# A two-layer transformer block on one core: the second layer's attention pipelined one stage deeper

**Profiler page.** One profiled execution on the slowest core, in us unless ns is written; L12 is line 12 of the kernel. 1 busy time (PEld: TensorE's weight loads), 2 busy tenths in 40 slices (PEclk: granted clock), 3 DMA queues, 4 the chain that ended last, 5 costly groups with the idle time before them and its releaser, 6 DMA issues.

```text
span 638.2 us, 11912 instructions
## 1 busy us (share of the span) xinstructions
PE 558.7 (88%) x4254; PEld 466.6 (73%) x4254; DVE 464.0 (73%) x988; ACT 293.3 (46%) x558; POOL 170.3 (27%) x303
## 2 busy tenths in 40 slices
PE   3678798999999999999888667899898989899987
PEld 2567687888888888888767445687777777777786
DVE  3798978778788787887988657784848584848454
ACT  4675444445454554545645352516252625343322
POOL 3674423344334343442442002011010101010000
PEclk9899889999999999999999895989899998989799
DMA  8900100000000000001413000000000000000000
GB/s 291 342 2 11 57 1 2 1 1 1 2 0 0 0 0 0 0 0 51 137 47 91 1 1 2 1 9 2 10 1 9 3 9 2 1 10 2 9 9 9
DMA packets 17053, 17.92 MB, mean 28 GB/s; under 512 B 2800, under 2 KB 14192, under 8 KB 17008
## 3 DMA queue, kind: packets, MB, share of 16 engines
q1 hardware_dynamic: 16576, 16.73, 8.4%
q10 hardware_dynamic: 432, 0.59, 0.3%
HBM read 16.27 MB, written 1.05 MB: 27 GB/s over the span
## 4 chain that ended last, share of the span: by engine, by line
PE 50%; DVE 29%; issue 10%; POOL 6%; ACT 4%; DMA 1%; DVEq 0%; SPq 0%; POOLq 0%; ACTq 0%
PE bank L1542 9%; PE bank L1548 9%; PE bank L1543 8%; PE bank L1544 8%; DVE Mx L1199 4%; POOL rs L460 3%; PE bank L1642 3%; PE bank L1814 3%; PE bank L1797 2%; PE bank L1673 2%; PE bank L1609 2%; DVE Ks L1059 2%; DVE ss L1027 1%; PE bank L1620 1%; DVE rsum L1071 1%
## 5 line engine op out<-in xcount | busy, mean ns | idle before, releaser
L460 POOL TENSOR_TENSOR rs<-rs,neg_half 128x4 f32<-128x4 f32 x64 | 65.5, 1023 | 5.0
L427 POOL TENSOR_TENSOR var<-mv,eps 128x1 f32<-128x1 f32 x32 | 6.3, 195 | 203.6 <-DVE mv L1252 192.5
L1542 PE MATMUL bank<-W1h,xfT 128*128 128x352 f32 (+1 forms) x144 | 55.1, 382 | 2.1 <-DVE QKT L1291 1.1
L721 ACT ACTIVATE V<-bank 128x512 f32<-128x512 f32 x64 | 38.4, 602 | 36.7 <-PE bank L1797 36.0
L470 POOL TENSOR_TENSOR Pr<-Pr,rinv 128x512 f32<-128x512 f32 x32 | 34.2, 1070 | 64.7 <-DVE rinv L1074 64.7
L1543 PE MATMUL bank<-W1l,xfT 128*128 128x352 f32 (+1 forms) x144 | 49.9, 347 | 0.0
L1544 PE MATMUL bank<-W1h,xfT 128*128 128x352 f32 (+1 forms) x144 | 49.6, 345 | 0.0
L1199 DVE TENSOR_REDUCE Mx<-bank 128x4 f32<-128x512 f32 x64 | 42.3, 683 | 8.4 <-PE bank L1782 8.4
L636 ACT ACTIVATE Pr<-Pr 128x512 f32<-128x512 f32 x32 | 20.2, 632 | 60.4 <-DVE Pr L1049 60.4
L458 POOL TENSOR_TENSOR rs<-ss,p_eps 128x4 f32<-128x4 f32 x64 | 12.8, 200 | 114.5 <-DVE ss L1027 114.5
L1542 PE MATMUL bank<-Woh,OTh 128*128 128x256 f32 x128 | 38.6, 301 | 2.3 <-DVE OTl L1065 2.3
(11 more groups left out here) (211 smaller groups left out, 1682.2 us busy)
## 6 DMA issues: line engine op xcount, KB each, us to landing
W1raw<-in_Wq SPq DMA_DIRECT2D x9, 256.0 KB, 6.0
Woraw<-in_Wo SPq DMA_DIRECT2D x4, 512.0 KB
W1raw<-in_e_gate SPq DMA_DIRECT2D x8, 176.0 KB, 2.5
W1raw<-in_e_up SPq DMA_DIRECT2D x8, 176.0 KB, 3.1
stage<-in_WuT SPq DMA_DIRECT2D x1, 1024.0 KB
stage<-in_WgT SPq DMA_DIRECT2D x1, 1024.0 KB
stage<-in_WdT SPq DMA_DIRECT2D x1, 1024.0 KB
out_x<-X SPq DMA_DIRECT2D x8, 128.0 KB, 1.7
```

Source lines behind the costliest of these rows:

```text
L460: e.tensor_tensor(rs[:, cols], rs[:, cols], neg_half[:, cols], ALU.pow).then_inc(rs_done, 1)
L721: e.activation(E2[:, j % 4, :], s_banks[j % 2][:, :], ACT.Exp, scale=float(D1) ** -0.5)\
L1542: e.matmul(out, lh, rh, start=start, stop=False)
```

**Old kernel.**

| | before |
|---|---|
| median of 3 runs | 641.84 us |
| the profiled execution: its own time | 640.07 us |
| its span in the profile | 638.2 us |
| TensorE matmul busy | 558.7 us (88%) |
| VectorE busy | 464.0 us (73%) |
| ScalarE busy | 293.3 us (46%) |
| GpSimd busy | 170.3 us (27%) |
| mean granted TensorE clock | 0.949 |

**Task.**

```python
# layer 1, cut; x (8, 128, 256), ctx (8, 128, 128), 32 heads of 8
q = (layernorm(x) @ Wq).reshape(b, n, 32, 8)
k, v = jnp.split(ctx @ Wkv, 2, axis=-1)              # reshaped like q
q, k = apply_axial_rope(q, pos), apply_axial_rope(k, pos)
w = jax.nn.softmax(jnp.einsum('bqhd,bkhd->bhqk', q, k) * scale, axis=-1)
attn = jnp.einsum('bhqk,bkhd->bqhd', w, v).reshape(b, n, 256)
x = x + jnp.tanh(g_xattn[1]) * (attn @ Wout + bout)
h = layernorm(x)                                     # experts: E = 8, F = 176, top 2
logits = h @ gate_w.T                                # w_te: softmax weights of the two largest
g, u = jnp.einsum('td,edf->tef', h, w_gate), jnp.einsum('td,edf->tef', h, w_up)
out = jnp.einsum('tef,efd->td', silu(g) * u * w_te[:, :, None], w_down)
x = x + jnp.tanh(g_ffn[1]) * out
```

**Change tried.** Step i of layer 1 now pairs the shifted scores of batch i with the scores of batch i+1, the projection of batch i+2, the context of batch i+3 and the experts of batch i-1. The packed queries (SQ), the turned keys (KT1) and the saved values (Vn) have two buffers each, by the parity of the batch. Scores of batch 1 and later all go through one bank (`sb_bank`), shifted scores through the other (`sa_bank`), group after group; the first half of the transposition back uses m2. The routing logits are no longer matmuls of their own: their eight columns stand behind the first gate chunk's weights, in the same matmuls, and `winners` reads them from there. `attn_norm` goes by halves, `hidden` is split into `gate_act` and `hidden`, `rope` into `rope` and `rope_sum`. `between_layers` also holds the scores of batch 1, spread, and the projection of batch 2. All orders are rewritten; those of TensorE and the step of VectorE are shown, ScalarE's and GpSimd's follow them.

```diff
-        SQ, SK = (front[:, n * BANK:(n + 1) * BANK].bitcast(F16).rearrange("p (h s d) -> p h s d", h=H1, s=4)
-                  for n in (2, 3))
-        QT1, KT1, QT2 = (front[:, n * BANK:(n + 1) * BANK].bitcast(F16).rearrange("p (t q) -> p t q", q=P)
-                         for n in (4, 5, 6))
-        On = front[:, 7 * BANK:7 * BANK + D]
-        Va = (Qs[:, :, :].rearrange("p h d -> p (h d)").rearrange("p (h c) -> p h c", c=32), Vb[:, :, :])
+        SQ = tuple(front[:, n * BANK:(n + 1) * BANK].bitcast(F16).rearrange("p (h s d) -> p h s d", h=H1, s=4)
+                   for n in (2, 3))
+        SK = front[:, 4 * BANK:5 * BANK].bitcast(F16).rearrange("p (h s d) -> p h s d", h=H1, s=4)
+        QT1, QT2 = (front[:, n * BANK:(n + 1) * BANK].bitcast(F16).rearrange("p (t q) -> p t q", q=P)
+                    for n in (5, 7))
+        KT1 = tuple(k.bitcast(F16).rearrange("p (t q) -> p t q", q=P)
+                    for k in (front[:, 6 * BANK:7 * BANK], KTr[:, 1, :]))
+        Va = tuple(v[:, :, :].rearrange("p h d -> p (h d)").rearrange("p (h c) -> p h c", c=32) for v in (Qs, Ks))
...
-        def max_banks(b):
-
-            return (m1, m2) if is_step(b, 0) else s_banks
+        def score_place(b, k):
+
+            if b == 0:
+                return k, s_banks[k % 2]
+            return k ^ 2, sb_bank
...
-                step(i, i < B, True, i < B - 1)
+                step(i, i < B, i + 1 < B, i + 2 < B, i + 3 < B)
...
             def c_stack(b):

                 r3 = rot.rearrange("p (s h d) -> p s h d", s=2, d=D1)
                 e.wait_ge(rope_done, b + 1)
-                wait_ge(e, t2_done, b)
+                wait_ge(e, t2_done, b - 1)
+                wait_ge(e, t1_done, b)
                 two = [P, H1, 2, D1]
-                e.activation(SQ[:, :, 0:2, :], r3[:, 0].unsqueeze(2).to_broadcast(two), ACT.Copy).then_inc(stack_hi, 1)
+                e.activation(SQ[b % 2][:, :, 0:2, :], r3[:, 0].unsqueeze(2).to_broadcast(two), ACT.Copy).then_inc(stack_hi, 1)
                 e.activation(SK[:, :, 0:3:2, :], r3[:, 1].unsqueeze(2).to_broadcast(two), ACT.Copy)\
                  .then_inc(stack_hi, 1)

             def t1k_save(b):
                 e.wait_ge(t1_done, b + 1)
-                wait_ge(e, st_done, SG * b)
-                e.activation(KT1.rearrange("p t q -> p (t q)"), m2[:, :].bitcast(F16), ACT.Copy)\
+                wait_ge(e, st_done, SG * (b - 1))
+                e.activation(KT1[b % 2].rearrange("p t q -> p (t q)"), m2[:, :].bitcast(F16), ACT.Copy)\
                  .then_inc(t1k_saved, 1)

             def exp_group(b, j):
                 e.wait_ge(st_done, SG * b + j + 1)
                 wait_ge(e, av_done, SG * b + j - 3)
-                e.activation(E2[:, j % 4, :], s_banks[j % 2][:, :], ACT.Exp, scale=float(D1) ** -0.5)\
+                e.activation(E2[:, j % 4, :], sa_bank[:, :], ACT.Exp, scale=float(D1) ** -0.5)\
                  .then_inc(e_done, 1)
...
-            def max_group(b, j):
-                e.wait_ge(sc_done, SG * b + j + 1)
-                if j == 0:
+            def max_group(b, k):
+                j, scored = score_place(b, k)
+                e.wait_ge(sc_done, SG * b + k + 1)
+                if k == 0:
                     wait_ge(e, m_split, 4 * b)
                 a = (j // HG) * HG * HG + j % HG
-                e.tensor_reduce(Mx[:, a:a + HG * (HG - 1) + 1:HG], max_banks(b)[j % 2][:, :]
+                e.tensor_reduce(Mx[:, a:a + HG * (HG - 1) + 1:HG], scored[:, :]
                                 .rearrange("p (h k) -> p h k", h=HG), AX.X, ALU.max).then_inc(smax_done, 1)
...
-                e.wait_ge(route_done, b + 1)
-                e.tensor_copy(lg[:, :], m1[:, D:D + EX]).then_inc(route_step, 1)
+                e.wait_ge(g_tanh, 4 * b + 1)
+                e.tensor_copy(lg[:, :], g_bank[:, 2 * CH:2 * CH + EX]).then_inc(route_step, 1)
...
             def c_turn(b):

                 e.wait_ge(c_xn, b + 1)
-                wait_ge(e, route_step, 7 * (b - 2) + 1)
                 if is_step(b, 0):
                     e.wait_ge(kt_saved, SLOTS - 1)
                     e.wait_ge(ft_lo, B - 1)
+                elif b <= 2:
+                    e.wait_ge(t1q_saved, b)
+                else:
+                    e.wait_ge(d_xlo, b - 2)
                 turn(turned_bank(b), lambda k: xn[:, 0, k * P:(k + 1) * P], KT, c_turned)
...
             def t2(b):

                 e.wait_ge(m_split, 4 * b + 4)
-                flat = SQ.rearrange("p h s d -> p (h s d)")
+                e.wait_ge(t1k_saved, min(b + 1, B - 1) + 1)
+                wait_ge(e, on_done, 2 * (b - 1) + 1)
+                flat = SQ[b % 2].rearrange("p h s d -> p (h s d)")
                 for k in range(SG):
                     ins = e.transpose(m2[:, :].bitcast(F16)[:, k * P:(k + 1) * P],
                                       flat[:, k * P:(k + 1) * P], ident16[:, :])
                 ins.then_inc(t2_done, 1)

-            def score_group(b, j):
-
-                if j == 0:
+            def score_group(b, k):
+
+                j, scored = score_place(b, k)
+                if k == 0:
                     e.wait_ge(t1q_saved, b + 1)
                     e.wait_ge(t1k_saved, b + 1)
-                    wait_ge(e, on_done, 2 * b)
-                elif j >= 2:
-                    e.wait_ge(smax_done, SG * b + j - 1)
+                if b > 0:
+                    e.wait_ge(smax_done, SG * b + k)
+                elif k < 2:
+                    e.wait_ge((o_lo, pt_saved)[k], SLOTS)
+                else:
+                    e.wait_ge(smax_done, k - 1)
                 rows = slice(32 * (j % HG), 32 * (j % HG) + 24)
                 for k in range(HG):
                     tile = HG * (j // HG) + k
-                    ins = e.matmul(max_banks(b)[j % 2][:, k * P:(k + 1) * P], QT1[rows, tile, :], KT1[rows, tile, :],
+                    ins = e.matmul(scored[:, k * P:(k + 1) * P], QT1[rows, tile, :], KT1[b % 2][rows, tile, :],
                                    start=True, stop=True)
                 ins.then_inc(sc_done, 1)


                 if j == 0:
                     e.wait_ge(t2_saved, b + 1)
-                elif j >= 2:
-                    e.wait_ge(e_done, SG * b + j - 1)
-                if is_step(b, 0) and j < 2:
-                    e.wait_ge((o_lo, pt_saved)[j], SLOTS)
+                    wait_ge(e, on_done, 2 * b)
+                wait_ge(e, e_done, SG * b + j)
                 rows = slice(32 * (j % HG), 32 * (j % HG) + 32)
                 for k in range(HG):
                     tile = HG * (j // HG) + k
-                    ins = e.matmul(s_banks[j % 2][:, k * P:(k + 1) * P], KT1[rows, tile, :], QT2[rows, tile, :],
+                    ins = e.matmul(sa_bank[:, k * P:(k + 1) * P], KT1[b % 2][rows, tile, :], QT2[rows, tile, :],
                                    start=True, stop=True)
                 ins.then_inc(st_done, 1)
...
             def back_turn(b, half):

                 e.wait_ge(ov_saved, 2 * b + half + 1)
-                e.wait_ge(e_done, SG * b + SG - 1 + half)
-                turn(s_banks[half], lambda k: OvT[half][:, k * P:(k + 1) * P], HG, back_done)
-
-            def ot2_turn(b, t1_of):
+                if half == 0:
+                    e.wait_ge(vn_saved, min(b + 2, B - 1) + 1)
+                    e.wait_ge(qk_saved, min(b + 2, B - 1) + 1)
+                else:
+                    e.wait_ge(e_done, SG * b + SG)
+                turn((m2, sa_bank)[half], lambda k: OvT[half][:, k * P:(k + 1) * P], HG, back_done)
+
+            def ot2_turn(b):

                 e.wait_ge(on_done, 2 * b + 2)
-                e.wait_ge(t1q_saved, t1_of + 1)
+                e.wait_ge(t1q_saved, min(b + 2, B - 1) + 1)
                 turn(m1, lambda k: On[:, k * P:(k + 1) * P], KT, ot2_done)
...
-            def logits(b):
-                e.wait_ge(d_xlo, b + 1)
-                for kt in range(KT):
-                    wh, wl = w2("route", kt, EX)
-                    ins = three(m1[:, D:D + EX], xfT[:, 0, kt * P:(kt + 1) * P], xfT[:, 1, kt * P:(kt + 1) * P],
-                                wh, wl, kt == 0, kt == KT - 1)
-                ins.then_inc(route_done, 1)
-
             def expert_half(b, c, m, out, done, used):

                 wait_ge(e, used, 4 * b + c)
                 for kt in range(KT):
-                    wh, wl = w2("exp", 4 * c + 2 * m + kt, 2 * CH)
-                    ins = three(out[:, 0:2 * CH], xfT[:, 0, kt * P:(kt + 1) * P], xfT[:, 1, kt * P:(kt + 1) * P],
-                                wh, wl, kt == 0, kt == KT - 1)
+                    n = 4 * c + 2 * m + kt
+                    a, z = exp_place(n), exp_place(n) + exp_width(n)
+                    ins = three(out[:, 0:z - a], xfT[:, 0, kt * P:(kt + 1) * P], xfT[:, 1, kt * P:(kt + 1) * P],
+                                w1h[:, a:z], w1l[:, a:z], kt == 0, kt == KT - 1)
                 ins.then_inc(done, 1)

-            def expert_gate(b, c):
```

(363 more changed lines are left out.)

255 lines of the change are left out of this document (132 added, 123 removed).

**Predicted.** The prediction took TensorE to bound the second layer, with its idle time and granted clock to be won. From 641.8 us it took 7, 4 and 2 and added 3: 631.8, say 632 us, range 617 to 647 us.

**Effect.** Faster: a run takes 7.3% less time than it did.

| | before | after |
|---|---|---|
| median | 641.35 us (4 runs, 640.5 to 645.65) | 596.13 us (4 runs, 592.26 to 597.5) |
| ratio after/before, 95% interval | | 0.927 (0.921 to 0.934) |
| the profiled execution: its own time | 640.07 us | 594.87 us |
| its span in the profile | 638.2 us | 592.9 us |
| TensorE matmul busy | 558.7 us (88%) | 524.7 us (88%) |

The account below looks back on a forecast made before the run.

Parts of the forecast that it names:

- Busy time taken as fixed: Second layer, from roughly 340 us: the arithmetic stays, so only TensorE's idle time and granted clock can be won.
- The clock: Second layer: denser work could also lift TensorE's granted clock of 0.89; not counted in the sum.
- The waits: Steady steps: spreading score groups among the experts wins back 1.2 of about 2 us idle per step, 7 us over six.
- the hand-over between the layers: 380 to 420 us, 8.0 us idle: scores of batch 1 and projection of batch 2 move in, 4 us back.
- The tail: Last two steps, 600 to 638 us: they lose filling, adding 3 us to 5.2 us already idle.
- The routing: Routing matmuls ride on the first gate matmuls as eight more columns: perhaps 2 us less over eight batches.
- The strongest way to the other side: Six steps, one bank each: groups wait for maxima or exponentials, losing 17 us, kernel 649 us; slower by over 1%: 0.19.

**Why the prediction was wrong.**

Forecast were 632 us, faster; measured were 596 us. The direction was right, and the size wrong by a factor of more than four (10 us forecast, 45 measured).

The main cause of the measured outcome is the place of the score groups: spread through the step, each beside a shifted group on other rows, instead of standing together at the end. With the scores and maxima of the next batch, and the order of the pieces around them, put back to the end of the step, the new kernel took 658.7 us instead of 596.1, more than the whole gain (that kernel also had costs of its own, so the 62.6 us are no measure of the effect). The runs show three ways in which the new order gains. The first is the step of the prediction that failed, the second it saw and left out, the third it had right.

1. *Busy time taken as fixed.* "The arithmetic stays, so TensorE's idle time, and the granted clock of its work, are what can be won": but for 2 us of routing, the sum puts the busy time at no change. Of the 45.6 us that the six steps after the hand-over lost, 38.3 were TensorE's busy time (182.3 to 144.0), part of it by the clock (point 2). At full clock on both sides a step lost 3.7 us of it, 28.6 to 24.9, with the same products. A score group alone among wide matmuls costs 0.5 us (2.5 us for five, measured by taking them apart): 0.3 us is the switch into and out of it, the rest its own four starts, 0.06 us apart. Beside a shifted group on other rows it costs almost nothing; with the two groups on the same rows the step took 1.3 us more. The routing columns as matmuls of their own took 0.5 us a step. The old step had 12 stands of small groups and the new one has 8, so an estimate from these prices is 4 x 0.5 = 2.0 us, with the routing 2.5 of the 3.7; the remaining 1.2 us are not explained by any run.

2. *The clock.* The prediction saw 0.89 and left it out of the sum. At the end of the old step TensorE issued small matmuls and waited for maxima; there, between 425 and 599 us, the granted clock fell to half five times, and a sixth time from 384 to 397 us, 50 us in all within the seven steps. A step with 6.8 us of half clock took about 2 us more than one without (33.2 against 31.3), so this was worth about 50 x 2/6.8 = 15 us, an estimate. It agrees with a run: useless matmuls added at that place of the old kernel removed 38 of the 50 us, and the seven steps took 219.7 instead of 230.4 us, 10.7 less, where 38 x 2/6.8 gives 11; the kernel became 7.9 us *faster*. Sixteen such matmuls per step, added to the kernel with late scores, took it from 658.7 to 636.3 us. The new order had no half clock in its steps in the profiled execution. What makes the clock fall stays open: one of the old kernel's steps kept full clock though TensorE was as busy at that place as in the others, and the kernel with five pairs taken apart had 17 us of half clock in its sixth step, although its full-clock steps were busy 27.4 of 28.1 us.

3. *The waits.* The forecast was 1.2 us per step over six steps, 7 us; TensorE's idle time in them fell by 7.3 us (13.0 to 5.8). This term was right, in mechanism and in size. (Between steps at full clock it is 2.0 of 2.7 us: at half clock TensorE's slower work had filled a part of the waits.)

As a sum: six steps at 5.7 us, and the first with about 2 us once its half clock is taken off, give about 36 us, the clock about 15, together the 51 us that the seven steps lost. The run with matmuls added to the old kernel bears this out: its seven steps took 219.7 us, 40.3 more than the new kernel's, with 12 us of half clock left in the first, which at the same price are 3.5 us.

The smaller terms: the hand-over between the layers was forecast to give 4 us. Up to the second residual it gave 1.6, since the work moved into it brought its time along, the half clock stayed what it was (17.1 us from 340 us on, before and after), and TensorE's waits for maxima grew from 3.1 to 5.5 us. The tail was to lose 3 us and lost 1.9. The routing was put at 2 us; at 0.5 us for eight batches it is 4. The strongest way to the other side, stalls because each score group waits for the maximum of the one before, did not occur in the steady step: 25.6 us for eight rounds leave each maximum of 0.69 us more than 3 us, and the waits list none; in the hand-over it did, with those 2.4 us. The range, 617 to 647 us, was built from idle time alone, and so could not hold the result.

**What to carry to other kernels.**

- TensorE's busy time is not its work. Where groups of small matmuls (few rows or columns of the array) stand alone among wide ones, count a fixed price for each stand, here about 0.5 us for four matmuls, and put independent groups on different rows side by side. Count the stands before and after a reordering (12 and 8 here).
- Read the granted clock step by step before pricing a reordering. If steps of one program differ in time by their clock alone, what precedes the fall is a place where denser work may pay twice; a few useless matmuls there are a cheap test of how much.
- Here the deeper pipeline paid its buffers less by the overlap itself (7.3 us of waits over six steps) than by the freedom to choose each piece's neighbour.

**What the runs showed of the hardware that was not expected.**

- Added work made a kernel faster, twice: 641.6 to 633.8 us and 658.7 to 636.3 us, with TensorE at full clock (2.4 rather than 1.2 GHz) where it had been at half.
- Score and shifted matmuls on different quarters of the rows started 10 to 20 ns apart; on the same quarter, the second group started 0.24 us after the first.
- A change from matmuls on the whole array to matmuls on 32 of its columns, both float32, put 0.09 us between two starts; a change from float32 to float16 on the whole array put nothing.
- float32 matmuls of 8 columns started 0.11 us apart, hardly less than the 0.12 us of 256 columns.
- A step of the new kernel takes 18% less time for the same multiplications (25.6 against 31.3 us), and VectorE is now busy 21.8 of its 25.6 us.
